# Router work moved into the cross attention's last batch, and one block for the rest of the routing and the dispatch

## What was changed

In the cross attention's last batch, at each of its 16 heads, two batches (one at the last head, 31 in all) are routed up to their logits: TensorE turns their rows straight from `x_sb`, ScalarE copies them out and makes the high float16 half, TensorE forms the logits one head later, DVE adds the bias, and GpSimd makes the low half. Tiles that this needs are allocated earlier, the staging of the cross attention's weights shares `y_t`, and the loops of the cross attention are unrolled on every engine. The rest is one block instead of two: it routes the last batch; TensorE issues 72 products of 256 columns, whose results nothing reads, while DVE chooses; the dispatch has three PSUM banks for each half, handled batch by batch, with ScalarE taking the low halves of every fourth batch as well; the low half of the first expert's first weights is made by DVE after the dispatch.

```diff
-        layer2(nc, a, x_sb, ident, half_neg, passed, sb_in, psum_in, sem)
-        layer3(nc, a, out, x_sb, ident, half_neg, passed, sb_in, psum_in, sem)
+        wr = sb("wr", [P, KD, E], F32)
+        br = sb("br", [T, E], F32)
+        logits = sb("logits", [T, B, E], F32)
+
+        y_t = sb("y_t", [P, KD, E, ES], F32)
+        y_cols = y_t[:, :, :, :].rearrange("p k e n -> p (k e n)")
+        x_split = y_cols.bitcast(F16)
+        x_hi, x_lo = (x_split[0:T, i * B * D:(i + 1) * B * D].rearrange("p (b d) -> p b d", d=D) for i in range(2))
+        layer2(nc, a, x_sb, ident, half_neg, passed, wr, br, logits, y_cols, x_hi, x_lo, sb_in, psum_in, sem)
+        layer3(nc, a, out, x_sb, ident, half_neg, passed, wr, br, logits, y_t, x_hi, x_lo, sb_in, psum_in, sem)
...
         def x_row(b):
-            return x_sb[:, bass.ds(b, 1), :].rearrange("p a d -> p (a d)")
-
-        def batches(eng, body):
-
-            body(0, 0)
-            body(1, 1)
-            with eng.Fori(1, B // 2 - 1) as i:
-                for par in range(2):
-                    body(2 * i + par, par)
-            body(B - 2, 0)
-            body(B - 1, 1)
+            return x_sb[:, b, :]
+
+        def batches(body):
+            for b in range(B):
+                body(b, b % 2)
...
+            def route_turn(s):
+                pe.wait_ge(x_done, routed(s)[-1] + 1)
+                ps = claim(use_number["RT", s, 0])
+                for i, b in enumerate(routed(s)):
+                    for k in range(KD):
+                        c = (i * KD + k) * T
+                        mm = pe.transpose(ps[:, c:c + T], x_sb[:, b, k * P:(k + 1) * P], ident[0:T, 0:T])
+                mm.then_inc(pb_ready, 1)
+
+            def route_logits(s):
+                turned = use_number["RT", s, 0]
+                pe.wait_ge(free_of(turned), freed(turned))
+                pe.wait_ge(router_loaded, 32)
+                ps = claim(use_number["RL", s, 0])
+                for i, b in enumerate(routed(s)):
+                    for k in range(KD):
+                        c = (i * KD + k) * T
+                        mm = pe.matmul(ps[0:T, i * E:(i + 1) * E], xr[:, s % 2, c:c + T], wr[:, k, :], start=(k == 0), stop=(k == KD - 1))
+                mm.then_inc(pb_ready, 1)
+
             def body(b, par):
                 for s in range(H):
                     turn_scores(b, s)
                     if not is_last(b):
                         piece(b + 1, 1 - par, s)
+                    else:
+                        if s > 0:
+                            route_logits(s - 1)
+                        route_turn(s)
                     if s % 2 == 0 and s + AHEAD < H:
                         scores(b, par, s + AHEAD)
                     elif s % 2 == 0 and not is_last(b):
@@ -1080,8 +1109,8 @@
                 piece(0, 0, s)
             for h in range(0, AHEAD, 2):
                 scores(0, 0, h)
-            for b in range(B):
-                body(b, b % 2)
+            batches(body)
+            route_logits(H - 1)
             values(B - 1, 1, H - 2)
...
+            def route_columns(s):
+                use = use_number["RT", s, 0]
+                act.wait_ge(pb_ready, ready(use))
+                if s >= 2:
+                    act.wait_ge(pb_ready, ready(use_number["RL", s - 2, 0]))
+                n = len(routed(s)) * KD * T
+                act.activation(xr[:, s % 2, 0:n], bank(use)[:, 0:n], ACT.Identity).then_inc(free_of(use), 1)
+                rows = slice(routed(s)[0], routed(s)[-1] + 1)
+                if s == 0:
+                    act.wait_ge(w_lo_done, len(weights))
+                act.activation(x_hi[:, rows, :], x_sb[:, rows, :], ACT.Identity).then_inc(x_hi_done, 1)
...
+            def route_bias(s):
+                use = use_number["RL", s, 0]
+                if s == 0:
+                    dve.wait_ge(router_loaded, 32)
+                dve.wait_ge(pb_ready, ready(use))
+                n = len(routed(s))
+                dve.tensor_tensor(logits[:, routed(s)[0]:routed(s)[-1] + 1, :], bank(use)[0:T, 0:n * E].rearrange("p (b e) -> p b e", e=E),
+                                  br[:, :].unsqueeze(1).to_broadcast([T, n, E]), ALU.add).then_inc(free_of(use), 1)
...
+            def split_rows(s):
+                settle(pool, passed, (x_hi_done, s + 1))
+                rows = slice(routed(s)[0], routed(s)[-1] + 1)
+                pool.tensor_tensor(x_lo[:, rows, :], x_sb[:, rows, :], x_hi[:, rows, :], ALU.subtract).then_inc(x_lo_done, 1)
...
+        def on_act(b):
+
+            return b % 4 == 3
...
+        def bank_slots(ps, b):
+            return ps[b % NB][:, 0:KD * SLOTS].rearrange("p (k e c) -> p k e c", k=KD, e=E)
...
-            def logits_of(g, par):
-                if is_first(g):
-                    pe.wait_ge(router_loaded, 32)
-                pe.wait_ge(xt_done, g + 1)
-                at_least(pe, logit_done, g - 1)
-                for b in range(G4):
-                    for k in range(KD):
-                        mm = pe.matmul(logit_ps[par][0:T, b * E:(b + 1) * E], xt[:, par, k, b * T:(b + 1) * T], wr[:, k, :],
-                                       start=(k == 0), stop=(k == KD - 1))
-                mm.then_inc(logit_ready, 1)
-
-            def body(g, par):
-                pe.wait_ge(xs_done, g + 1)
-                at_least(pe, xt_done, g - 1)
-                for k in range(KD):
-                    for b in range(G4):
-                        mm = pe.transpose(turn_ps[2 * par + k][:, b * T:(b + 1) * T], xs[:, par, b, k * P:(k + 1) * P], ident[0:T, 0:T])
-                mm.then_inc(turn_ready, 1)
-                if not is_first(g):
-                    logits_of(g - 1, 1 - par)
-
-            groups(pe, body)
-            logits_of(NG - 1, 1)
+            for k in range(KD):
+                mm = pe.transpose(turn_ps[:, k * T:(k + 1) * T], x_sb[:, LAST, k * P:(k + 1) * P], ident[0:T, 0:T])
+            mm.then_inc(turn_ready, 1)
+            pe.wait_ge(xt_done, 1)
+            for k in range(KD):
+                mm = pe.matmul(logit_ps, xt[:, k * T:(k + 1) * T], wr[:, k, :], start=(k == 0), stop=(k == KD - 1))
+            mm.then_inc(logit_ready, 1)
+            busy = ident[:, :].bitcast(F16)
+            for _ in range(KEEP):
+                pe.matmul(turn_ps[:, 0:2 * P], busy[:, 0:P], busy, start=True, stop=True)
             pe.wait_ge(step, 16)
             pe.wait_ge(const_done, 4)
-            pe.matmul(count_ps[0:T, 0:B * E], earlier[:, :], work["left"][:, :, :].rearrange("p b e -> p (b e)"),
+            pe.matmul(count_ps, earlier[:, :], work["left"][:, :, :].rearrange("p b e -> p (b e)"),
                       start=True, stop=True).then_inc(count_ready, 1)
+            for b in range(B):
+                if b % G4 == 0:
+                    pe.wait_ge(gather_done, b // G4 + 1)
+                if b == LAST:
+                    pe.wait_ge(x_lo_done, 1)
+                if b >= NB:
+                    pe.wait_ge(hi_done, b - NB + 1)
+                    pe.wait_ge(*taken(b - NB))
+                for src, ps, done in ((x_hi, hi_ps, hi_ready), (x_lo, lo_ps, lo_ready)):
+                    for k in range(KD):
+                        mm = pe.matmul(ps[b % NB][:, k * SLOTS:(k + 1) * SLOTS], src[:, b, k * P:(k + 1) * P], gather[:, b, :],
+                                       start=True, stop=True)
+                    mm.then_inc(done, 1)
 
         @block.scalar
         def _(act):
-            def body(g, par):
-                act.wait_ge(turn_ready, g + 1)
-                at_least(act, logit_ready, g - 1)
-                for k in range(KD):
-                    ins = act.activation(xt[:, par, k, :], turn_ps[2 * par + k][:, 0:GT], ACT.Identity)
-                ins.then_inc(xt_done, 1)
-                act.activation(x_hi[:, bass.ds(G4 * g, G4), :], x_sb[:, bass.ds(G4 * g, G4), :], ACT.Identity).then_inc(x_hi_done, 1)
-                if isinstance(g, int) and g == NG - 2:
-                    weights_high(act, 0, 0, 0, 0)
-
-            groups(act, body)
+            act.wait_ge(turn_ready, 1)
+            act.activation(xt[:, :], turn_ps[:, 0:KD * T], ACT.Identity).then_inc(xt_done, 1)
+            act.activation(x_hi[:, LAST, :], x_sb[:, LAST, :], ACT.Identity).then_inc(x_hi_done, 1)
             act.wait_ge(step, 2)
             act.activation(work["exp"][:, :, :], logits[:, :, :], ACT.Exp).then_inc(exp_done, 1)
-            weights_high(act, 0, 0, 0, 1)
+            for which in range(2):
+                weights_high(act, 0, 0, 0, which)
+            for b in range(B):
+                act.wait_ge(hi_ready, b + 1)
+                act.activation(slots_of(buf_hi, b), bank_slots(hi_ps, b), ACT.Identity).then_inc(hi_done, 1)
+                if on_act(b):
+                    act.wait_ge(lo_ready, b + 1)
+                    act.activation(slots_of(buf_lo, b), bank_slots(lo_ps, b), ACT.Identity).then_inc(lo_done_act, 1)
 
         @block.vector
         def _(dve):
```

(140 more changed lines are left out.)

120 lines of the change are left out of this document (41 added, 79 removed).

## What the kernel has to compute

```python
x = _layernorm(x + _L0_xattn_ref(x, ctx_1024, ...))     # B=32, T=112, D=256
# _L0_ffn_ref
cap = max(1, int(T / E * CAPACITY_FACTOR))               # 17
probs = softmax(x @ Wr + br)                             # E=8
topk_p, topk_e = top_k(probs, 2)
pos = position of each choice in its expert's queue      # from a cumulative sum over the rows
keep = pos < cap
buf = zeros.at[flat_idx].add(x_rep * keep)               # dispatch to E x B*cap slots
h = relu(buf @ W1 + b1); y = h @ W2 + b2                 # by expert
out = sum over the 2 choices of y[flat_idx] * p * keep
x = _layernorm(x + out)
```

## Where the time went without the edit

| | |
|---|---|
| time, median of 3 runs | 2368.42 us (2366.4 to 2376.06) |
| the profiled execution's own time | 2368.95 us |
| its span in the profile | 2367.0 us |
| PE / DVE / ACT / POOL busy | 94% / 66% / 59% / 31% |
| mean granted TensorE clock | 0.964 |

### One profiled run, no edit

One profiled execution on the slowest core, in us unless ns is written; L12 is line 12 of the kernel. 1 busy time (PEld: TensorE's weight loads), 2 busy tenths in 40 slices (PEclk: granted clock), 3 DMA queues, 4 the chain that ended last, 5 costly groups with the idle time before them and its releaser, 6 DMA issues. The chain is left out here.

```text
span 2367.0 us, 60858 instructions
## 1 busy us (share of the span) xinstructions
PE 2215.9 (94%) x20706; PEld 1659.8 (70%) x20706; DVE 1552.4 (66%) x4402; ACT 1385.2 (59%) x3136; POOL 744.0 (31%) x1303
## 2 busy tenths in 40 slices
PE   5999999999996599999999999999999999779998
PEld 4776876876875367776767677777767676668886
DVE  4545545545544478777777777787777777466657
ACT  5556446446441467677676767676776767444444
POOL 1121221211211344444454544444444544100003
PEclk8999999999998799999999999999999999659999
DMA  5100000000000300000000000000000000212302
GB/s 137 36 2 1 0 0 0 0 0 0 0 1 1 100 11 14 15 9 15 9 15 10 15 9 15 12 13 15 9 15 9 15 2 2 73 22 87 106 1 63
DMA packets 45672, 50.94 MB, mean 22 GB/s; under 512 B 19120, under 2 KB 37664, under 8 KB 45504
## 3 DMA queue, kind: packets, MB, share of 16 engines
q1 hardware_dynamic: 45504, 48.45, 6.9%
HBM read 44.78 MB, written 3.67 MB: 20 GB/s over the span
## 5 line engine op out<-in xcount | busy, mean ns | idle before, releaser
L1393 POOL TENSOR_SCALAR p_norm<-p,p_rec 112x375 f32<-112x375 f32 x512 | 303.2, 593 | 638.2 <-DVE p_rec L1236 575.1
L1240 DVE TENSOR_TENSOR pt_lo<-b_t,pt_hi 125x336 f16<-125x336 f32 x512 | 258.0, 504 | 149.0 <-ACT pt_hi L1128 143.9
L1231 DVE CUSTOM_DVE_ANT_0 s_neg<-b_s,mask_bias 112x375 f32<-112x375 f32 x512 | 274.8, 537 | 94.0 <-PE b_s L1007 89.3
L1128 ACT ACTIVATE pt_hi<-b_t 125x336 f16<-125x336 f32 x512 | 227.3, 444 | 145.1 <-PE b_t L1016 141.3
L1122 ACT ACTIVATE p<-s_neg,neg_max 112x375 f32<-112x375 f32 x512 | 308.1, 602 | 1.3 <-DVE neg_max L1231 1.3
L1016 PE MATMUL b_t<-ident,p_norm 112*125 112x112 f32 x1536 | 274.6, 289 | 10.7 <-POOL p_norm L1393 5.4
L1016 PEld LDWEIGHTS b_t<-ident,p_norm 112*125 112x125 f32 x1536 | 216.1, 191 | 51.8 <-POOL p_norm L1393 28.9
L646 POOL TENSOR_SCALAR_AFFINE_SELECT sm<-sm 112x448 f32<-112x448 f32 x128 | 71.5, 581 | 433.1 <-ACT sm L430 433.1
L1116 ACT ACTIVATE v_hi<-b_pb 125x512 f16<-125x512 f32 x192 | 114.8, 598 | 111.3 <-PE b_pb L64 111.1
L62 PE MATMUL b_pb<-cn_hi,b_wk_hi 128*128 128x375 f16 x512 | 165.9, 324 | 1.9 <-DVE b_wk_lo L1267 1.9
L64 PE MATMUL b_pb<-cn_hi,b_wk_lo 128*128 128x375 f16 x512 | 165.1, 322 | 0.0
(11 more groups left out here) (246 smaller groups left out, 6460.4 us busy)
## 6 DMA issues: line engine op xcount, KB each, us to landing
w_raw<-in_L_ffn_W_dram SPq DMA_DIRECT2D x16, 1024.0 KB, 7.4
ctx<-in_ctx_dram SPq DMA_DIRECT2D x32, 375.0 KB
out_dram<-c_z SPq DMA_DIRECT2D x8, 448.0 KB, 3.2
x_sb<-in_x_dram SPq DMA_DIRECT2D x1, 3136.0 KB, 19.1
ff<-in_L_attn_w_dram SPq DMA_DIRECT2D x2, 1024.0 KB, 7.1
b_stage<-in_L_xattn_Wkv_dram SPq DMA_DIRECT2D x2, 1024.0 KB, 10.0
mask<-in_mask_BxS_bf_dram SPq DMA_DIRECT2D x32, 41.0 KB, 2.6
a_raw<-in_L_attn_wq_dram SPq DMA_DIRECT2D x1, 1024.0 KB, 5.0
```

The source lines that it names most:

```text
L1128: act.activation(pt_hi[:, h % 4, :], t_ps[h % 2][0:JP, 0:JT * T], ACT.Identity).then_inc(pt_hi_done, 1)
L1231: dve.tensor_tensor_reduce(s_neg[:, h % 2, :], s_ps[h % 2][0:T, 0:S2], mask_bias[:, par, :], -1.0, 3.4e38, ALU.add, ALU.min, neg_max[:, h ...
L1240: dve.tensor_tensor(pt_lo[:, h % 4, :], t_ps[h % 2][0:JP, 0:JT * T], pt_hi[:, h % 4, :], ALU.subtract).then_inc(pt_lo_done, 1)
L1393: pool.tensor_scalar(p_norm[:, h % 4, :], p32[:, h % 4, :], p_rec[:, h % 4:h % 4 + 1], 0.0, ALU.mult, ALU.add).then_inc(p_norm_done, 1)
```

## Forecast, written ahead of the run

TensorE was taken to bound the router, busy 4.00 of 4.00 us at half clock. Terms +11 -2.5 -34 +1 -7.5 -0.4 +2.3 gave about -30 us, so 2338 us; range 2326 to 2352, faster 0.93.

## Timing with the edit

New time over old: 0.9893, so faster.

The changed kernel takes 2346.44 us, median of 10 runs (2334.26 to 2361.28), against 2374.22 us (2366.4 to 2383.89, also 10). The ratio is 0.9893, interval [0.9869, 0.9917]: about 25 us faster (the two medians differ by 27.8). The profiled execution took 2348.64 us with a span of 2346.9, 20.1 us less than before.

A forecast was written before the change was run, and what follows sets the result against it.

The forecast's parts named there:

- The router, minus 34: Router of 37.2 us, bound by TensorE at half clock: shrinks to one batch, a serial chain of about 3 us; minus 34.
- plus 11 for the moved work: Cross attention's last batch: some 17 us of moved TensorE work at full clock against some 8 us idle; plus 11, estimated.
- minus 2.5 for a kept clock: Cross attention's last batch: with TensorE's clock kept, the output product and values lose 2.5 us.
- The strongest other side: Last batch at half clock grows 35 us; 72 products and dispatch stay half clock, +6, no gain: about 2377 us; slower 0.02.
- the forecast's sentence on the clock: Cross attention's last batch: a busier TensorE should keep its clock, so the output product and values lose 2.5 us.
- The choice, plus 1: Choice after the router, 10.3 us: stays, but the 72 products may hold its count back; plus 1.
- The dispatch, minus 7.5: Dispatch: eight casts handed from DVE to ScalarE and TensorE's share halved, about 17 us instead of 24.4; minus 7.5.
- minus 0.4 for the boundary: One block instead of two: a block boundary goes; minus 0.4 us.
- plus 2.3 for the first expert's low weights: After the dispatch's last cast: the first expert's low weights, once hidden in the router, now follow; plus 2.3 us.
- Unrolled loops at nothing: Cross attention's unrolled code: priced at no cost or gain.

## Looking back

### Why the prediction was right, and where it was not

The main cause of the measured gain: the router block of the kernel before, 37.9 us of small float32 products with TensorE busy nearly throughout at half clock, shrinks to 2.9 us. That is 35.0 us, and the shorter dispatch gives 7.9 us more. Against it stand 22.7 us by which the cross attention's last batch grows in the profiled execution, the one that has no projections for a next batch and was given the routing of 31 batches. Put back into the block, with all else as changed, the router took 36.0 us and the kernel 2357.3 us instead of 2346.4 (2374 before).

- **The time.** 2338 us was forecast, with 2326 to 2352; 2346.4 was measured, inside. A gain of 30 us was forecast and about 25 measured (ratio 0.9893), 20 in the profiled execution. The forecast counted from 2368.4 us, the median of three runs; that of ten is 2374.2. In the profiled execution one term was 14 us worse than forecast, and the others made up 4 of them: that the time still fell inside is owed in part to the width of the range.
- **The router, minus 34: right.** 35.0 us. One batch's chain through four engines takes 2.9 us, as the 3 us of the forecast had it.
- **The last batch, plus 11 for the moved work and minus 2.5 for a kept clock: the step that failed, and it failed by the clock.** The batch grew by 22.7 us in the profiled execution, from 39.1 to 61.9; in the profile of the kernel without the 72 products that nothing reads, which has the same code there, it took 52.8, a growth of 13.7. The forecast put the work into idle time at full clock and held that "a busier TensorE should keep its clock". The profile says otherwise: busy 9.70 us of 10 at 1.00, then 9.99 of 10 at 0.50, and from there each head waits for TensorE. The router of before had already shown a TensorE busy 4.00 of 4.00 us at half clock, and the prediction quoted that row. The size at full clock was about right: while the clock held, the first heads took 2.66 us each, against 2.10 with the logits left out. Over 16 heads that is 9 us on top of the 37.3 us measured without the logits, so a batch of some 46, an estimate: 7 us more than before, where 8.5 were forecast. At half clock a head took 3.84 us. The closing part of the batch, from its last low half on, which was to gain 2.5 us from the clock, went from 8.45 us to 7.55, and to 8.41 in that of the kernel without the 72 products.
- **The strongest other side.** The prediction named it itself: half clock in this batch too, 35 us more in it, and no gain. That is what happened, for about two thirds of it. A slower kernel did not follow, because the batch grew by 22.7 us and not by 35 and because the dispatch got 7.9 us shorter, which hardly hangs on the clock (below).
- **What in the moved work did it.** The logits, products of float32 with 8 columns. With these left out of the last batch and the turns, copies and splits kept, the heads ran at a clock of 1.00, where they had 0.77 before the change, and the batch took 37.3 us, 1.8 us less than before: for the turns, the forecast's sentence on the clock held. With the float16 halves moved alone it took 37.8 us. With the logits kept and 96 dense float16 products of 256 columns added (six at each head, read by nothing), the clock stayed at 1.00 and the batch took 55.3 us. So of the 24.6 us that the logits cost in the profiled execution some 9 are their own time at full clock, by the estimate above, and 16 are the clock; in the execution in which the clock held longer, 9 and 6.
- **The rule behind it.** The Trainium skill, in "TensorE: Matmul & The Clock Gate", section "Part 1: The HAM clock gate", says that a hardware monitor lowers TensorE's clock by default and that activity releases it, between 1.2 and 2.4 GHz. The two levels agree with the trace (0.50 and 1.00). That a TensorE which the profile counts as busy keeps its clock does not follow, and did not hold: it was busy 35.5 of 37.2 us of the old router, and 35.3 of 36.0 with the router put back, at a clock of 0.50 to 0.51. Here the measurement decides.
- **The choice, plus 1: right.** It grew by 0.4 us; the count came 0.7 us later behind the 72 products.
- **The dispatch, minus 7.5, minus 0.4 for the boundary, plus 2.3 for the first expert's low weights: right in sign, 2.3 us short in size.** The sum forecast was -5.6, measured -7.9; to the last cast the dispatch now takes 13.9 us instead of some 17. The forecast counted 14 us of work on DVE and on ScalarE and still gave the stage 17; DVE's waits for TensorE fell from 4.9 us to 0.2. The reason given was half right. The forecast credited the clock as well as the shift of eight casts to ScalarE. The casts are there: 9.1 us of DVE's time instead of 13.7. But without the 72 products the dispatch took 14.5 us, though it began at half clock, and with the 72 products alone in the old kernel the whole of it took 24.0 us (24.4 without), though it began at full clock. It is the new arrangement (three banks a half, batch by batch waits, casts shared out) that makes it short. How the vanished waits divide between banks and batch by batch waits was not tried apart.
- **Unrolled loops at nothing: nearly right.** From the first to the last batch's second head the cross attention takes 1166.4 us instead of 1167.4.
- **The 72 products.** All that follows the last batch takes 274.9 us with them and 274.8 without. They earn nothing that a profile shows. The median without them was 12 us higher (2358.4), with overlapping intervals, and why stays open.

### What to carry to other kernels

Filling another stage's idle TensorE time pays only if the clock survives what is put there: read the granted clock of the stage that the work comes from, since work that ran busy at half clock may bring half clock to its new place. Price the parts of a move apart: turns, copies and splits cost nothing here, the small logits products 15 to 25 us, depending on when the clock fell. When a stage of short products and casts is slow, look at the waits between its engines before warming the clock ahead of it.

### What the runs showed of the hardware that was not expected

- Busy share and clock went apart: the router's turns and 8-column float32 products ran at 0.50 to 0.51 for 36 to 37 us at a busy share of 0.95 to 0.98, while the heads of the last batch with the turns and without the logits kept 1.00 at a share of 0.72 to 0.89, and without either had 0.77 to 0.81 at a share of 0.71 to 0.73.
- Six unread float16 products of 256 columns at each head (0.81 us at full clock) held the clock at 1.00 over the 48 us of the heads, in which it otherwise fell (one profile with them, two without). They cost 0.67 us a head at full clock (3.33 us against 2.66), so the batch took 55.3 us, between the 52.8 and 61.9 of the two without.
- The moment at which the clock falls in the same code differs between executions: 14 us after the last batch's second head in one profile, some 30 in another, worth 9 us (61.9 and 52.8).
